# Self-attention slots of a fused Mamba and transformer kernel: the first projection of a slot stands ahead of the scores on TensorE

**Trace summary.** The page is one execution under the profiler, slowest core; times in us unless marked ns, Lnnn a source line. Parts: engine busy times, 40 slices in busy tenths (PEclk is TensorE's granted clock), DMA queues, the critical chain, the costliest instruction groups (busy, mean ns, idle before and its releaser), DMA issues. The chain is left out here.

```text
span 940.2 us, 11599 instructions
## 1 busy us (share of the span) xinstructions
PE 787.2 (84%) x3124; PEld 496.8 (53%) x3124; DVE 769.7 (82%) x1366; ACT 643.7 (68%) x1408; POOL 617.9 (66%) x558
## 2 busy tenths in 40 slices
PE   5588887887979888788788787677899999989978
PEld 2254554544545545355455554355566665558953
DVE  1289999999999999899999999994887776847723
ACT  4587878877878877778887787673666666735423
POOL 2289999999999999999999898995000000014300
PEclk9689999989999999899998899888999999999989
DMA  3558443532525416234254164200000000000000
GB/s 109 225 194 302 158 169 108 210 126 106 200 78 210 169 59 229 91 135 170 92 193 169 63 225 143 83 1 0 1 1 2 0 0 1 1 1 1 1 0 22
DMA packets 16082, 95.14 MB, mean 101 GB/s; under 512 B 3188, under 2 KB 5592, under 8 KB 7832
## 3 DMA queue, kind: packets, MB, share of 16 engines
q1 hardware_dynamic: 16024, 94.48, 28.1%
HBM read 93.30 MB, written 1.18 MB: 100 GB/s over the span
## 5 line engine op out<-in xcount | busy, mean ns | idle before, releaser
L1369 POOL TENSOR_TENSOR hc<-hs,bc 128x640 f32<-128x640 f32 (+1 forms) x256 | 377.1, 1473 | 18.0 <-DVE hs L1202 9.7
L1462 PE MATMUL psum<-hc,ident 128*128 128x320 f32 (+1 forms) x1024 | 323.4, 452 | 68.4 <-POOL hc L1369 67.8
L1462 PEld LDWEIGHTS psum<-hc,ident 128*128 128x128 f32 x1024 | 199.5, 203 | 179.3 <-POOL hc L1369 116.9
L1359 POOL TENSOR_TENSOR drive<-uu,bc 128x320 f32<-128x320 f32 x256 | 221.0, 863 | 23.7 <-DVE uu L1248 23.7
L1202 DVE TENSOR_TENSOR_SCAN hs<-psum,drive 128x320 f32<-128x320 f32 x256 | 208.1, 813 | 24.1 <-ACT psum L949 21.4
L1195 DVE TENSOR_TENSOR_SCAN hs<-drive,psum 128x320 f32<-128x320 f32 x256 | 205.1, 801 | 0.1
L949 ACT ACTIVATE psum<-dt,nega 128x320 f32<-128x320 f32 x256 | 134.0, 523 | 68.2 <-DVE hs L1202 66.3
L958 ACT ACTIVATE drive<-dt,nega 128x320 f32<-128x320 f32 x256 | 138.4, 547 | 0.0
L396 POOL COPY dt<-hs 128x256 f32<-128x256 f32 (+1 forms) x8 | 3.1, 397 | 183.9 <-DVE hc L365 171.4
L1212 DVE TENSOR_TENSOR psum<-psum,bc 128x320 f32<-128x320 f32 x256 | 122.0, 476 | 1.5
L1414 PE MATMUL psum<-hn,wtap 128*128 128x320 f32 x256 | 86.5, 466 | 19.4 <-DVE xi L1226 14.9
(11 more groups left out here) (148 smaller groups left out, 1156.4 us busy)
## 6 DMA issues: line engine op xcount, KB each, us to landing
bc<-x_scratch SPq DMA_DIRECT2D x64, 1280.0 KB, 6.4
wtap<-w_taps SPq DMA_DIRECT2D x4, 512.0 KB, 7.1
win<-w_in SPq DMA_DIRECT2D x4, 256.0 KB, 6.2
wq<-w_q SPq DMA_DIRECT2D x2, 512.0 KB, 8.6
wo<-w_o SPq DMA_DIRECT2D x2, 512.0 KB, 12.7
x_scratch<-xd SPq DMA_DIRECT2D x16, 40.0 KB, 1.5
h<-xT SPq DMA_DIRECT2D x1, 512.0 KB, 4.5
wout<-w_out SPq DMA_DIRECT2D x4, 128.0 KB, 6.2
```

The costliest lines, as they stand in the source:

```text
L1359: pool.tensor_tensor(dbu1[:, s % NBUF, :], uu1[:, n % 2, :], row(n, s, 1), ALU.mult)\
L1369: pool.tensor_tensor(hc[:, s % NBUF, :, lo:], hs[:, s % NBUF, :, lo:], c_s, ALU.mult).then_inc(S["hc_ready"], 1)
L1462: i = mm(bank(Y_BANK + hf, lo), ident[:, :], hc[:, s % NBUF, hf, lo:], start=False, stop=s == STATES - 1)
```

**Old kernel.**

- median of 3 runs: 943.84 us (943.47 to 946.81)
- profiled execution: 942.16 us, span 940.2 us
- mean granted TensorE clock: 0.947
- PE busy: 787.2 us (84%)
- DVE busy: 769.7 us (82%)
- ACT busy: 643.7 us (68%)
- POOL busy: 617.9 us (66%)
- 711 to 737 us, inside self-attention: PE busy 26.00 of 26.00 us, DVE 19.74, ACT 17.36
- 810 to 830 us, end of the last batch: PE busy 18.50 of 20.00 us, DVE 13.12, ACT 12.10

**Computes.**

```python
def _attn(xq, xc, Wq, Wk, Wv, Wo, bo):
    q = (xq @ Wq).reshape(B, N, HEADS, D_HEAD)
    k = (xc @ Wk).reshape(B, S, HEADS, D_HEAD)
    v = (xc @ Wv).reshape(B, S, HEADS, D_HEAD)
    scores = jnp.einsum('bnhd,bshd->bhns', q, k) * scale
    attn = jax.nn.softmax(scores, axis=-1)
    out = jnp.einsum('bhns,bshd->bnhd', attn, v).reshape(B, N, HEADS * D_HEAD)
    return out @ Wo + bo
...
x = _L0_xattn_ref(...)
x = _attn(_ln(x, g1, b1), _ln(x, g1, b1), Wq1, Wk1, Wv1, Wo1, bo1) + x
x = _attn(_ln(x, g2, b2), context, Wq2, Wk2, Wv2, Wo2, bo2) + x
x = _geglu_ff(_ln(x, g3, b3), Wp, bp, Wf, bf) + x
```

**Modification.** In each self-attention slot, TensorE issues the slot's first fill (a projection of this kernel's self-attention, or in the last batch of the cross-attention's keys and values) ahead of the scores and no longer behind them. The waits go with the fills. The programs of the other engines are as they were.

```diff
             def slot(c, b, prev, nxt):
                 P = PAIRS * b + c
-                after_scores, after_values = ((c, None), (None, c), (None, c))[c] if c < len(LATE) else \
+                before_scores, after_values = ((c, None), (None, c), (None, c))[c] if c < len(LATE) else \
                     SLOTS.get(c, (None, None)) if nxt else (None, None)
                 kv = () if nxt else kv_of(c)
+                if before_scores is not None:
+                    fill_slot(before_scores, b)
+                if kv:
+                    kv_fill(pe, kv[0])
                 if nxt or c + 1 < PAIRS:
                     scores(P + 1, c + 1)
-                if after_scores is not None:
-                    fill_slot(after_scores, b)
                 if c == 1 and not nxt:
                     norm_var(pe, 1, 0, FILL_BANK)
-                if kv:
-                    kv_fill(pe, kv[0])
                 if c == 2 and prev:
```

**Predicted.** The prediction took TensorE to set the pace, with VectorE's shifted chain of row maximum, normalizing and copy coming onto the path: 7.2 - 0.7 + 3.9 = 10.4 us, so 943.8 becomes 954.2 us, range 949.5 to 957.5.

**Effect.** The edit cost 1.5% of the run time.

| | before | changed |
|---|---|---|
| median of 6 runs | 943.65 us (940.64 to 946.81) | 957.85 us (954.51 to 962.93) |
| ratio | | 1.015 (95% interval 1.0125 to 1.0174) |
| span of the profiled execution | 940.2 us | 956.5 us |
| self-attention, from the start of its first scores to the start of its last output projection | 170.11 us (660.19 to 830.30) | 184.33 us (660.71 to 845.04) |
| DVE idle before the row maximum (L540), waiting for the scores | 10.4 us | 34.9 us |

The kernel became 14.2 us slower by the medians, and in the profiled executions self-attention alone became 14.22 us longer. The other 2.1 us between the two spans lie outside self-attention, 0.5 us ahead of it and 1.6 us behind it, where the change does nothing. The predicted direction came out, but the time lies 0.35 us above the stated range: 14.2 us were lost where 10.4 us had been added up.

The account below looks back on a forecast made before the run.

Parts of the forecast that it names:

- The predicted direction: Whole kernel: slower, given a chance of 0.88, against 0.08 for within half a per cent and 0.04 for faster.
- the stated range: Whole kernel: a time of 949.5 to 957.5 us, around a forecast of 954.2 us.
- TensorE sets the pace, its instructions stay the same: Middle of a self-attention batch: a two-projection slot takes 5.07 us, matmul groups end to end; the change removes no instruction.
- Four slot boundaries in each of three batches lose 0.6 us each, 7.2 us: Next slot's first projection waits for VectorE's copy of the second, shifted 0.97 us behind normalizing; 4 x 0.6 x 3 us.
- The last batch's key and value projections lose 3.9 us: Last batch: the copy ended 0.15 us before the next scores, so four boundaries lose 0.8 to 1.1 us each.
- the wait named: Last batch, slot boundaries: waiting for the slot's last VectorE copy, said to cost 0.8 to 1.1 us at each of four.
- The slots without that wait give back 0.7 us: Self-attention slots whose boundary has no wait for VectorE's copy: TensorE's gain stays, about 0.7 us together.
- the sum of 10.4 us: Whole kernel: total predicted loss, 7.2 - 0.7 + 3.9 us, taking 943.8 to 954.2 us.
- The way to a faster kernel: Slot boundaries: if the projection does not wait for VectorE's copy, 23 slots x 0.1 us are gained, 941.5 us; chance of faster 0.04.
- About 0.1 us less a slot on TensorE: Self-attention slots: estimated gain, as the step scores to projection took 1.06 us and the one out of the transposes 0.97.

**Why the direction was right and the size too small.**

The main cause of the 14.2 us is VectorE's fixed order of work. Moving the first projection ahead of the scores starts the scores one projection later, by about 1 us, and with them VectorE's row maximum and normalizing of each slot. The copies out of PSUM that VectorE makes behind these, and that TensorE needs soon after, had far less than 1 us of slack. With only the self-attention projections of slots 3 to 7 moved, self-attention became 6.98 us longer; with VectorE's copy placed ahead of normalizing and TensorE's new order kept, only 0.35 us.

- **TensorE sets the pace, its instructions stay the same.** Right. The distances in the trace grew by waits, and by the half clock behind one of them.
- **Four slot boundaries in each of three batches lose 0.6 us each, 7.2 us.** Right in mechanism, a little too large. The copy of the slot before ends later than TensorE is ready, and each boundary measured 0.50 to 0.56 us, 6.4 us in all. The estimate put the copy 0.03 us behind normalizing; in the trace it begins 0.08 us before normalizing ends (769.89 + 1.14 = 771.03 against 770.95).
- **The last batch's key and value projections lose 3.9 us, since a slot's last copy ended only 0.15 us before the next scores.** The size is right, partly by luck: moved alone they cost 4.18 us of self-attention, and 4.2 us in the changed kernel. But the wait named grew by only 0.21 and 0.16 us. The wait that cost 3.7 us stands inside the slot: the second projection needs VectorE's half of the copy of the first, which comes behind the row maximum. It went from 0.78, 0.34, 0 and 0 us to 1.41, 1.41, 1.02 and 1.02 us. The two sizes agree because either wait grows by about the same shift of 1 us. That this wait is the cause was read from the traces; no run took it away.
- **The slots without that wait give back 0.7 us.** This is the step that failed. Of 23 slots with a moved projection, 16 were counted as losing time; the other seven are slot 0 of each batch and slot 3 of the first three, and each was given a gain of 0.1 us with no look at what else stands behind VectorE's shifted work. The three changes from slot 7 to slot 0 did give back 0.6 us, and slot 3 lost 0.35 us. The large loss is behind slot 0, where two things wait: the values of slot 1, for the copy of the transposed probabilities, which had been done only 0.14 us ahead of them, and, in the last batch, the mean of the layer norm, for the copy that frees the bank. They cost 1.07, 1.06 and, after 0.3 us came back, 1.8 us, together 3.9 us that the sum of 10.4 us lacked. With slot 0's projection moved alone the same waits appeared, and the kernel took 947.17 us beside 945.39 us; self-attention became 4.87 us longer, of which 1.40 us belong to a stretch at half clock that the other executions did not have.
- **Part of that is the clock.** In the last batch TensorE stood idle for 2.37 us before the mean, where it had been 1.76 us, and came back at half rate. From the mean to the transposes it took 1.87 us and not 0.96, and from the transposes to the scores 1.52 us and not 0.97: 1.5 of the 2.1 us lost there, while the wait itself grew by only 0.6 us. The sum had no term for it. With the copy of this projection placed ahead of the row maximum the wait was gone, the mean took 1.12 us and the clock stayed at 1.00.
- **The way to a faster kernel, that VectorE's copy is not what the projection waits for.** Refuted: with only the self-attention projections moved the kernel took 952.45 us, and 945.31 us when VectorE's copy stood ahead of normalizing; the same copy placed there in the kernel before changed nothing (944.10 beside 943.91 us).
- **About 0.1 us less a slot on TensorE.** From slot 7 to slot 0, where nothing waits, it was 0.19 us (4.16 to 3.97). With the copy ahead of normalizing, where the projection starts 0.06 us after that copy's end, the slot was 5.05 us against 5.07, so next to nothing. Why the two differ was not tested.

**What to carry to other kernels.**

When work is moved ahead of what another engine waits for, take the shift and carry it through that engine's whole program order, slot by slot: every product behind the shifted work, not only the one that seems to be the bottleneck, has to be compared with the moment when it is used. Rows of before show that slack, if the time from a copy's end to the start of a reader that waits for it is taken off: here 0.14 us ahead of the reader meant no slack at all, and the full shift of about 1 us was lost. And where the consumer waits for an engine that does something not urgent first, swapping two instructions there can make up for it: here the earlier copy took 6.6 of 7.0 us back. At slot 0, with that slot's projection moved as well, the kernel took 941.28 us beside 943.91 us before (ratio 0.9945 to 0.9985), and self-attention was 1.52 us shorter. Where the shifted engine works for the consumer at more than one point of a slot, find the wait that grows first; the one at the slot's end need not be it.

**What the runs showed of the hardware.**

A wait of TensorE can cost more than its length. Stretches of the changed kernel in the last batch; the columns are the stretch, its length, busy time (instructions) of PE, PEld, DVE, ACT and POOL, granted clock, DMA share and GB/s:

```profile
790.00:792.40 2.40, 0.09 (x2) 0.00 (x0) 2.33 (x8) 0.38 (x1) 0.00 (x0) 0.93 0.00 0
792.50:794.00 1.50, 1.50 (x2) 0.69 (x3) 0.00 (x0) 0.00 (x0) 0.00 (x0) 0.50 0.05 11
796.00:798.00 2.00, 2.00 (x12) 0.87 (x12) 1.61 (x2) 2.00 (x8) 0.00 (x0) 1.00 0.00 0
```

After 2.37 us of idling the granted clock was 0.50, the level of 1.2 GHz, and it was 1.00 (2.4 GHz) again from 796 us. TensorE had been at work at 1.00 before it idled, and it worked on without a pause (the mean, then the transposes) until the clock rose. The kernel with slot 0's projection moved alone showed the same; the kernel before idled for 1.76 us there and stayed at 1.00. The Trainium skill, page "TensorE: Matmul & The Clock Gate", section "HAM oscillation — how this bites in real kernels", states that waiting between groups of matmuls makes the array fall back to half rate, so that the next group starts slow; the rows agree. A wait does not always do it: early in the first batch TensorE waited 1.37 and 0.88 us with one group between, in the changed kernel and in the one with slot 0's projection moved alone, and the clock stayed at 1.00 in the profiled execution of the first and fell to 0.50 in that of the second.

The distance from the start of one group to the start of the next also depends on the pair. In the kernel before, the step from the scores (which split the array by rows, 64*128) to a projection on the whole array was 1.06 us, and so was the step from a projection to the values (which split it by columns, 128*64); the step from a projection to the transposes, both on the whole array, was 0.96 us. The Trainium skill, page "TensorEngine Tiling (Array Packing)", section "Key Properties", states that changing the tiling mode drains TensorE. These rows fit it, but others do not show a price for a change of form: the step from the transposes to the scores was 0.97 us, and from a projection to the scores it was 0.96 us at 786.98 of the changed kernel and 1.06 us at 766.07. No run took the change of form away by itself, so what it costs stays open.
